# Cross attention of a Perceiver layer with the scores transposed: keys on the rows, four heads a group

**Profile.** One profiled execution on the slowest core, in us unless ns is written; L12 is line 12 of the kernel. 1 busy time (PEld: TensorE's weight loads), 2 busy tenths in 40 slices (PEclk: granted clock), 3 DMA queues, 4 the chain that ended last, 5 costly groups with the idle time before them and its releaser, 6 DMA issues.

```text
span 916.1 us, 16004 instructions
## 1 busy us (share of the span) xinstructions
PE 890.0 (97%) x5978; PEld 832.9 (91%) x5978; DVE 526.3 (57%) x1068; ACT 441.4 (48%) x999; POOL 126.3 (14%) x51
## 2 busy tenths in 40 slices
PE   6999999999999999999999999999999999999878
PEld 5899999999999999999999999999999998888778
DVE  7655555555555555565556555555555555688875
ACT  5544544444444544454445444554454444655542
POOL 6600030002200130004000400040000002380000
PEclk9999999999999999999999999999999999999999
DMA  7200020002000100010001000010004001040000
GB/s 244 73 1 1 1 72 1 1 1 73 0 0 0 72 0 0 0 72 0 0 0 66 6 0 0 12 59 0 0 0 138 1 1 47 27 147 1 2 1 24
DMA packets 14193, 26.17 MB, mean 29 GB/s; under 512 B 2760, under 2 KB 12240, under 8 KB 13136
## 3 DMA queue, kind: packets, MB, share of 16 engines
q1 hardware_dynamic: 11504, 25.18, 8.0%
q10 hardware_dynamic: 2656, 0.53, 0.3%
HBM read 25.18 MB, written 0.52 MB: 28 GB/s over the span
## 4 chain that ended last, share of the span: by engine, by line
PE 91%; DVE 6%; ACT 2%; issue 1%; DMA 0%; DVEq 0%
PE ps L1047 31%; PE ps L1140 21%; PE ps L1142 11%; PE ps L1032 10%; PE ps L967 6%; PE ps L1038 3%; PE ps L1062 3%; PE ps L1022 2%; PE ps L1055 2%; DVE heads L882 1%; PE ps L1343 1%; DVE xn L658 1%; DVE fp L814 1%; PE ps L1161 0%; DVE att L874 0%
## 5 line engine op out<-in xcount | busy, mean ns | idle before, releaser
L1047 PE MATMUL ps<-ctxT,qp 128*128 128x400 f32 (+1 forms) x1536 | 333.9, 358 | 0.2
L1140 PE MATMUL ps<-ctxs,probsT 128*128 (+2 forms) x832 | 309.5, 409 | 0.0
L1047 PEld LDWEIGHTS ps<-ctxT,qp 128*128 128x128 f32 x1536 | 264.1, 189 | 4.9 <-DVE ctxT L700 1.9
L1142 PE MATMUL ps<-ctxs,probsT 128*128 (+2 forms) x832 | 231.9, 279 | 0.0
L707 DVE TENSOR_TENSOR probsT<-ps,probsT 128x512 fp32r<-128x512 f32 (+1 forms) x256 | 150.2, 588 | 126.6 <-ACT probsT L457 125.5
L1140 PEld LDWEIGHTS ps<-ctxs,probsT 128*128 128x128 f32 (+1 forms) x832 | 156.6, 188 | 29.3
L457 ACT ACTIVATE probsT<-ps 128x512 fp32r<-128x512 f32 (+1 forms) x256 | 131.9, 516 | 86.9 <-PE ps L1032 86.1
L1142 PEld LDWEIGHTS ps<-ctxs,probsT 128*128 128x128 f32 (+1 forms) x832 | 157.4, 189 | 0.0
L1032 PE MATMUL ps<-ident,probs 128*128 128x128 f32 (+1 forms) x832 | 132.9, 273 | 2.1 <-issue 1.2
L1032 PEld LDWEIGHTS ps<-ident,probs 128*128 128x128 f32 (+1 forms) x832 | 102.1, 140 | 11.9 <-issue 1.8
L467 ACT ACTIVATE probs<-ps,negmax 128x1200 f32<-128x1200 f32 x64 | 80.8, 1262 | 61.2 <-DVE negmax L728 61.2
(11 more groups left out here) (101 smaller groups left out, 917.0 us busy)
## 6 DMA issues: line engine op xcount, KB each, us to landing
raw<-in_ctx_dram SPq DMA_DIRECT2D x8, 1536.0 KB
WKs<-in_L_xattn_WK_dram SPq DMA_DIRECT2D x4, 256.0 KB, 4.8
WQs<-in_L_xattn_WQ_dram SPq DMA_DIRECT2D x4, 256.0 KB, 6.1
WVs<-in_L_xattn_WV_dram SPq DMA_DIRECT2D x1, 1024.0 KB, 11.9
nat<-in_L_attn_q_w_dram SPq DMA_DIRECT2D x1, 1024.0 KB, 5.5
nat<-in_L_attn_k_w_dram SPq DMA_DIRECT2D x1, 1024.0 KB, 8.0
nat<-in_L_attn_v_w_dram SPq DMA_DIRECT2D x1, 1024.0 KB, 10.4
WOs<-in_L_xattn_WO_dram SPq DMA_DIRECT2D x1, 1024.0 KB, 5.2
```

The lines of the kernel that those rows point to most:

```text
L1047: ins = pe.matmul(ps[:, SC + n, 0:w], qp[:, a, k, :], ctxT[:, c, k, n * CW:n * CW + w], start=(r == 0), stop=(r == len(order) - 1))
L1140: pe.matmul(ps[:, ACC, :], probsT[0:r, 0, j, :], ctxs[0:r, b % 2, j, :, :].rearrange("p a d -> p (a d)"), start=(j == 0), stop=False)
L1142: ins = pe.matmul(ps[:, ACC, 0:D], probsT[0:r, 1, j, :], ctxs[0:r, b % 2, j, 0, :], start=False, stop=(j == NJ - 1))
```

**Timings so far.**

- time, median of 3 runs: 918.66 us (918.6 to 920.24)
- the profiled execution, time: 918.34 us
- its span: 916.1 us
- TensorE matmul (PE) busy: 890.0 us, 97%
- weight loads (PEld) busy: 832.9 us, 91%
- VectorE (DVE) busy: 526.3 us, 57%
- ScalarE (ACT) busy: 441.4 us, 48%
- GpSimd (POOL) busy: 126.3 us, 14%
- chain that ended last: PE 91%, DVE 6%, ACT 2%, issue 1%

**Task.**

```python
# x: (8, 64, 256)   ctx: (8, 1601, 256)   16 heads of 64
def xattn(Q, K, V, WQ, WK, WV, WO, bO):          # Q = layernorm(x), K = V = ctx
    q = (Q @ WQ).reshape(N, ql, 16, 64)
    k = (K @ WK).reshape(N, kl, 16, 64)
    v = (V @ WV).reshape(N, kl, 16, 64)
    compat = einsum('nqhk,nlhk->nhql', q, k) / 8
    weights = softmax(compat, axis=3)
    attn = einsum('nhqk,nkhv->nqhv', weights, v).reshape(N, ql, 1024)
    return attn @ WO + bO
x = x + xattn(layernorm(x), ctx, ctx, ...)
x = x + self_attn(layernorm(x), ...)             # softmax over the query axis
x = x + ffn(layernorm(x), ...)
```

**Change tried.** Scores are computed transposed: the 128 keys of a tile are the rows, and the columns are 256 = 4 heads x 64 queries, so two steps of before are one group (32 groups). Exponentials then come out in the layout that the value product wants, and the transposes of the probabilities go. With keys on the rows:

- the maximum over the keys is a running maximum of DVE over seven banks, two small transposes, a reduction, two transposes that broadcast it, and a copy by ACT; DVE subtracts it from all scores into SBUF (`shift`);
- ACT takes each exponential twice, once rounded to F32R and once in float32; GpSimd subtracts the two (`low_part`);
- GpSimd also adds the probabilities over the key tiles (`add_up`), and a product with ones sums over the rows and broadcasts. The next group's `shift` waits until these sums are done;
- the value product has ctx as the stationary side: 13 tiles x 2 halves x 3 matmuls of 256 columns. Its output is already transposed;
- the product of the queries by WK is done for two batch elements at once, without zero blocks;
- the split context is a single buffer; GpSimd refills it, in three parts, in the first group of each batch element.

All loops are unrolled. The buffers are laid out anew. At the seam, the split of WO and of most heads is done by GpSimd during the last four groups, the transposes of the self-attention weights move from the gap before the first projections into the projections (order q, k, v, then v, q, k), and q2 and kT2 hold half of the tokens.

```diff
+    QW = 4 * DH          # 256
+    NG = NB * NU         # 32 groups
+    ctxs = sb("ctxs", [P, NJ, 2, D], F32R)
+    pr = sb("pr", [P, 2, NJ, QW], F32R)
+    pf = sb("pf", [P, NJ, QW])
...
 # GpSimd
+            def low_part(g, i):
+                pool.wait_ge(exp_done, NBK * g + i + 1)
+                pool.tensor_tensor(pair(pr[:, 1, :, :], i), pair(pf, i), pair(pr[:, 0, :, :], i).bitcast(F32),
+                                   ALU.subtract).then_inc(lo_done, 1)
+            def add_up(g, i):
...
+                pool.wait_ge(sum_step, (NBK - 1) * g + i - 1)
+                if i < NBK - 1:
+                    pool.tensor_tensor(sum2[:], sum2[:], pair(pf, i), ALU.add).then_inc(sum_step, 1)
+                    return
+                pool.tensor_tensor(sum2[0:JR, 0, :], sum2[0:JR, 0, :], pf[0:JR, JF, :], ALU.add).then_inc(sum_step, 1)
+                pool.wait_ge(sum_step, (NBK - 1) * g + i)
+                pool.tensor_tensor(psum_c[:, g % 2, :], sum2[:, 0, :], sum2[:, 1, :], ALU.add).then_inc(sum_ready, 1)
...
+            for g in range(NG):
+                b, u = g // NU, g % NU
+                if b and u == 0:
+                    for i in range(NBK):
+                        low_part(g, i)
+                        if i % 2 == 1:
+                            split(b, i // 2)
+                    for i in range(NBK):
+                        add_up(g, i)
                 else:
+                    for i in range(NBK):
+                        low_part(g, i)
+                        add_up(g, i)
+                if g == NG - 4:
...
+                    pool.tensor_copy(WOp[:, 0, :, :], WOs[:]).then_inc(wo_hi, 1)
+                    pool.wait_ge(wo_hi, 1)
+                    pool.tensor_tensor(WOp[:, 1, :, :], WOs[:], WOp[:, 0, :, :].bitcast(F32), ALU.subtract
+                                       ).then_inc(wo_ready, 1)
+                if g == NG - 3:
...
+                    heads_split(0, 0, 2)
+                    heads_split(1, 2, 4)
+                if g == NG - 2:
+                    heads_split(2, 4, 6)
+                    heads_split(3, 6, 7)
 # ScalarE
+            def exps(g, i):
+                act.wait_ge(shifted, NBK * g + i + 1)
+                if g:
+                    act.wait_ge(av_done, NBK * (g - 1) + i + 1)
+                act.activation(pair(pr[:, 0, :, :], i), pair(pf, i), ACT.Exp, scale=SCALE)
+                act.activation(pair(pf, i), pair(pf, i), ACT.Exp, scale=SCALE).then_inc(exp_done, 1)
 # VectorE
+            def shift(g, i):
+                if i == 0:
+                    dve.wait_ge(mb_ready, g + 1)
+                    if g:
+                        dve.wait_ge(sum_ready, g)
+                rows, w = (P, 2) if i < NBK - 1 else (JR, 1)
+                dve.tensor_tensor(pair(pf, i), s_bank(i), mb[0:rows, :].unsqueeze(1).broadcast_to([rows, w, QW]),
+                                  ALU.subtract).then_inc(shifted, 1)
 # TensorE
-            def probs_transposes(b, t, i, last):
...
-                for r, (k, a, c) in enumerate(order):
-                    ins = pe.matmul(ps[:, SC + n, 0:w], qp[:, a, k, :], ctxT[:, c, k, n * CW:n * CW + w],
-                                    start=(r == 0), stop=(r == len(order) - 1))
+            def scores(g, j):
+                b = g // NU
+                order = [(k, a, c) for k in range(KD) for a, c in ((0, 0), (1, 0), (0, 1))]
+                for r, (k, a, c) in enumerate(order):
+                    ins = pe.matmul(ps[0:keys(j), j // 2, (j % 2) * QW:(j % 2 + 1) * QW], ctxT(b, c, j)[:, k, :],
+                                    qp[:, qp_slot(g), a, k, :], start=(r == 0), stop=(r == len(order) - 1))
...
+            def values(g, k, i):
...
+                    pe.wait_ge(lo_done, NBK * g + i + 1)
+                for j in range(2 * i, min(2 * i + 2, NJ)):
+                    r = keys(j)
+                    for a, c in ((0, 0), (1, 0), (0, 1)):
+                        ins = pe.matmul(ps[:, OB, k * QW:(k + 1) * QW], ctxs[0:r, j, c, k * P:(k + 1) * P],
+                                        pr[0:r, a, j, :], start=(j == 0 and a + c == 0), stop=(j == NJ - 1 and c == 1))
...
+            for g in range(1, NG):
+                s_phase(g)        # scores of g, each pair of tiles behind shift(g-1); sums and WV product of g-2
+                a_phase(g - 1)    # values of g-1; maximum transposes and broadcast of g; WK product of g+1
```

More of the change, by code:

```diff
@@ L46, in perceiver_layer @@
     SCALE = float(DH) ** -0.5
[L47 to L57, removed]
+    assert SQ == DH and 0 < JR < P and NT == 8 and JF == 12 and D == 2 * P and NB == 8
     place = [SBUF_START]
@@ L121, in perceiver_layer @@
     F4 = 4 * NM * D
[L122 to L130, removed]
@@ new lines, in perceiver_layer @@
+    assert 2 * X4 + 2 * W4 <= 4 * 2 * NJ * QW
+    WOs = sb("WOs", [P, NT, D], at=base + 3 * W4)
+    WOp = sb("WOp", [P, 2, NT, D], F32R, at=base + 4 * W4)
+    headsP = [sb("headsP0", [P, NT, TOK], F32R, at=ctxA0_at), sb("headsP1", [P, NT, TOK], F32R, at=ctxA0_at + 2 * W4)]
+    xs = sb("xs", [P, NI, D], at=ctxA0_at + 4 * W4)
+    bo_row = sb("bo_row", [P, D], at=ctxA0_at + 4 * W4 + X4)
+    nat_at = ctxA0_at + 4 * W4 + X4 + 4 * D
+    nat = [sb(f"nat{n}", [P, NT, D], at=nat_at + n * W4) for n in range(3)]
@@ new lines, in perceiver_layer @@
+    xn_at = nat_at + 3 * W4
+    xn = sb("xn", [P, NI, D], at=xn_at)
+    xnT = sb("xnT", [P, 2, KD, TOK], F32R, at=xn_at + X4)
+    wp_at = xn_at + 3 * X4
+    wp = [sb(f"wp{n}", [P, 2, KD, HD], F32R, at=wp_at + 2 * n * W4) for n in range(3)]
+    wp.append(sb("wp3", [P, 2, NT, D], F32R, at=base + 5 * W4))
+    nat.append(sb("nat3", [P, KD, HD], at=base + 7 * W4))
+    att = sb("att", [P, 2, 2 * NT, SQ], at=wp_at + 6 * W4)
+    fp = [sb("fp0", [P, 2, KD, HID], F32R, at=base + 8 * W4),
+          sb("fp1", [P, 2, KD, HID], F32R, at=wp_at + 7 * W4),
+          sb("fp2", [P, 2, NM, D], F32R, at=wp_at + 4 * W4)]
@@ L208, in perceiver_layer, with ct_units, qk_event @@
         FFN_N = 2 * NM
-        PROJ = [(kind, h, n) for h in range(2) for kind, count in (("v", 4), ("q", NT), ("k", NT)) for n in range(count)]
+        def ct_units(g):
+            b, u = g // NU, g % NU
+            if u == 0 and b:
+                return [(b, n) for n in range(UA, NBK)]
+            if u >= NU - 2 and b < NB - 1:
+                return [(b + 1, 2 * (u - NU + 2)), (b + 1, 2 * (u - NU + 2) + 1)]
+            return []
+        def qk_event(g):
+            b, u = g // NU, g % NU
+            return (b // 2) * NU + u if g < NG and b % 2 == 0 else None
@@ L213, in dve_done @@
+        SPLITS = ((0, 6, P, 3), (6, JF, P, 6), (JF, NJ, JR, NBK))
+        PROJ = [(kind, h, n) for h, kinds in ((0, "qkv"), (1, "vqk")) for kind in kinds
+                for n in range(4 if kind == "v" else NT)]
         def dve_done(u):
@@ L301, in _ @@
-            sp.wait_ge(ring_filled, ct_base(NB - 1) + NCT)
-            sp.wait_ge(ctx_ready, NB)
-            sp.wait_ge(av_filled, NT * (NB - 1))
+            sp.dma_start(lb_row[:], row(l_b.rearrange("a n -> (a n)"), D)).then_inc(rows_loaded, 16)
+            sp.dma_start(vb_row[:], row(v_b.rearrange("h a p -> (h a p)"), HD)).then_inc(rows_loaded, 16)
+            with nc.allow_non_contiguous_dma("one column per tile of two heads"):
+                sp.dma_start(qb_col[:], q_b.rearrange("(t h) a p -> (h a p) t", h=2)).then_inc(rows_loaded, 16)
+                sp.dma_start(kb_col[:], k_b.rearrange("(t h) a p -> (h a p) t", h=2)).then_inc(rows_loaded, 16)
@@ new lines, in _ @@
+            for b in range(1, NB):
+                sp.wait_ge(cs_ready, 3 * b)
+                sp.wait_ge(ct_filled, NBK * b)
+                load_raw(b)
+            sp.wait_ge(qk_filled, NG // 2)
+            sp.dma_start(WOs[:], WO.rearrange("(t p) n -> p t n", p=P)).then_inc(wo_loaded, 16)
+            sp.wait_ge(s_filled, NBK * (NG - NU))
+            sp.dma_start(xs[:], x_tok).then_inc(xs_loaded, 16)
+            sp.dma_start(bo_row[:], row(bO, D)).then_inc(xs_loaded, 16)
+            sp.wait_ge(s_filled, NBK * NG)
@@ new lines, in _, with heads_split @@
+            for n in range(3):
+                split(0, n)
+            def heads_split(i, b0, b1):
+                pool.wait_ge(heads_done, NU * b1)
+                lo, hi = b0 * SQ, b1 * SQ
+                pool.tensor_copy(headsP[0][:, :, lo:hi], headsT[:, :, lo:hi]).then_inc(hp_hi, 1)
+                pool.wait_ge(hp_hi, i + 1)
+                pool.tensor_tensor(headsP[1][:, :, lo:hi], headsT[:, :, lo:hi], headsP[0][:, :, lo:hi].bitcast(F32),
+                                   ALU.subtract).then_inc(hp_ready, 1)
@@ L426, in _ @@
             wkT_copy(0)
-            wkT_copy(1)
+            wq_split_hi(0)
             xnT_split_hi(0, 0)
             xnT_split_hi(0, 1)
-            wq_split_hi(0)
+            wkT_copy(1)
+            wq_split_hi(1)
+            table(ACT.Exp, 1)
+            q_copy(0)
+            qk_split_hi(0)
+            q_copy(2)
```

(271 more changed lines are left out.)

853 lines of the change are left out of this document (280 added, 573 removed).

**After the run.** Run time went up by 2.6%.

The changed kernel takes 943.02 us (937.41 to 945.55, four runs) against 918.63 us: ratio 1.0255, 95% interval 1.0205 to 1.0304. It is slower.

What follows compares the result with a forecast made beforehand. TensorE was taken to bound the cross attention, with GpSimd becoming the second bound. From 918.7 us, less 52, plus 25 and 5 of stall and 2 for transposes, gave 899; it predicted 898 us, range 872 to 930.

Steps and rivals of the forecast that it cites:

- The gain: Cross attention: a group needs 21.9 us of TensorE where two steps took 23.5, so 52 us less over 32 groups.
- The rates that it took from the old trace: Cross attention on TensorE: 256-column matmuls cost 0.12 us, so scores and values, 78 each, take 9.3 us each.
- GpSimd's prices: Cross attention: about 1.3 us for 512 columns, some 17 us a group, 10.7 more for the context's split in first groups.
- The way to end slower: GpSimd's small operations cost a fifth more, its loop passes 23 us in every group, about 945 us; slower had chance 0.20.
- some 6 us of slack: First group of a batch element: TensorE has some 6 us of slack against GpSimd's loop of 30 us.
- about 3.5 us of stall a batch element: First group of each batch element: TensorE stalls about 3.5 us, 25 us over seven.
- a GpSimd loop of 30 us: Cross attention: GpSimd's loop takes 30 us in a batch element's first group, 19 to 20 in most groups.
- 2 us for shift and exponential: Cross attention: about 2 us of shift and exponential come before GpSimd's next work.
- the splits of WO and heads: At the seam, where WO and the heads are split too: 5 us more of stall.
- the moved transposes: Self-attention weights' transposes, now among the projections, where DVE already paces: perhaps 2 us more.

**Why the prediction was wrong.**

**The main cause.** The kernel is slower because the split of each new context stands in GpSimd's queue, in the first group of a batch element, ahead of the sums that release the next group's shift. GpSimd's chain there is 28 us with hardly a gap, TensorE waits, and seven such groups cost 70 us together (30.0 to 34.2 us each, an ordinary group 21.8), of a kernel that takes 943.0 us against 918.6. With the split's work left out six of those groups took 20.9 to 22.3 us (the seventh met a stall of another kind), and the kernel 867.9. With the same split on ScalarE and VectorE it took 896.1, which is faster than before (ratio 0.976).

**The gain was right.** The prediction said that a group needs 21.9 us of TensorE, where two steps had taken 23.5 with their share of the context's transposes, and that 52 us go over the kernel. Ordinary groups measured 21.8 us, 87.3 for four, where a batch element had taken 94.8 (23.7 for two steps): 7.5 us a batch element, nearly 60 in all. The rates that it took from the old trace (256 columns in 0.12 us) held.

**GpSimd's prices were right.** It put an operation of 512 columns at 1.3 us; it took 1.30. It put the split at 10.7 us; the chain shows 10.9 (1.42 + 3.51, the same again, 0.35 + 0.73). The way to end slower that it named, small operations a fifth dearer and 945 us, gives almost the measured time for a reason that did not occur; that nearness is chance.

**The step that failed** was "TensorE has some 6 us of slack there, so I expect about 3.5 us of stall a batch element". The measured excess of a first group was 8 us in odd and 12 in even batch elements, 70 us instead of 25. The 3.5 does not even follow from the prediction's own terms: a GpSimd loop of 30 us, a group of 21.9 and 6 us of slack leave 2. Slack means here the time for which TensorE can go on without the late result. Three things were missed.

- *The slack was counted to the wrong instruction.* It was taken up to the first scores behind the values, which need one shift. In even batch elements the WK product for two batch elements stands in the middle of the value phase and waits for two shifts, so TensorE stopped there for 8.20 us with 33 matmuls queued behind it, whose last low part had been done at 242.35 us, 9.7 us before. In odd ones the wait before the first scores was 3.74 us, about what was forecast. But the context's transposes right behind them needed five shifts, which take VectorE 3.09 us in all, and the group held more waits: for low parts (0.81), for those shifts (0.74 to 0.87) and for the maximum (0.2 to 0.9). An engine takes its queue in order, so slack ends at the first entry that waits.
- *GpSimd began later than assumed.* The first exponential writes a buffer that the first pair of the values' second half still reads. So it started at 320.67 us, and GpSimd at 321.9, 3.8 us after the maximum's broadcast (317.85 to 318.07), where the prediction had 2 us for shift and exponential.
- *The clock.* Behind each stall the granted clock was half: in the changed kernel 0.51 between 350 and 357 us.

```profile
330.00:350.00 20.00, 15.03 (x123) 14.45 (x122) 5.46 (x8) 0.39 (x1) 19.14 (x16) 1.00 0.23 82
350.00:357.00 7.00, 5.64 (x26) 5.12 (x28) 4.58 (x8) 6.40 (x13) 5.17 (x5) 0.51 0.01 2
```

(stretch: us, then PE, PEld, DVE, ACT, POOL busy, granted clock, DMA share, GB/s.) That is 1.2 GHz, its lower level, and it followed 3.74 us of idle. Keeping TensorE occupied through the stalls with matmuls that nobody reads brought the clock from 0.958 to 0.987 and the kernel to 934.7 us. By the groups that filling gave 2.4 to 2.6 us back in an even and at most 0.7 in an odd batch element, about 10 of the 70 us. Of the other 60, some 50 are idle time. The remaining 10 are half-clock work in the odd batch elements, and to remove it gained nothing, since TensorE came sooner to waits for VectorE and ScalarE. The Trainium skill, page "TensorE: Matmul & The Clock Gate", Part 1, says that the clock is gated by how busy TensorE has lately been; the trace agrees, in that the clock fell behind stalls and stayed up where the same stalls were filled.

**The seam.** The prediction gave 5 us for the splits of WO and heads and 2 for the moved transposes. GpSimd works without a pause of over 0.1 us from the last context split to 806.7 us, and the last value product waited for low parts:

```profile
802.41 0.98 PE L1060 MATMUL ps<-pr,ctxs 128*128 128x256 f32 x6 [1.48 <-POOL pr L397]
804.87 1.65 PE L1060 MATMUL ps<-pr,ctxs 128*128 128x256 f32 x6 [1.48 <-POOL pr L397]
```

That is 5 to 9 us with the half clock behind it. It is not shown to be the seam's splits alone. From the last maximum transpose to the last value matmul the changed kernel takes 34.0 us. With the context's split moved to ScalarE and VectorE it takes 25.9, although GpSimd still does the seam's splits there, and 25.9 again with those moved as well; the totals of these two (896.1 and 893.4) differ by less than their scatter. In the first of them GpSimd had no context to split, and it could catch up while TensorE stood still for 8.8 us at another wait. So the seam's splits cost the changed kernel this much only on top of a GpSimd that was already behind.

The moved transposes did not lengthen the end. This is the last value matmul of the old kernel, whose cross attention thus ends at 784.4 us and not at about 776:

```profile
784.09 0.28 PE L1142 MATMUL ps<-ctxs,probsT 65*128 65x256 f32 x1
```

From there to the end of the span the old kernel takes 131.8 us, and the changed one, from 813.9 to 943.8, takes 129.8. Of the span, 916.1 - 58 (31 groups at 23.7 - 21.8) + 70 + 9 - 2 makes 935; some 9 us of the 943.8 are not assigned. Part may be that the last group has no scores beside it: even with all splits moved, GpSimd's alternating low parts and sums stood on the chain there for 14.6 us (742.9 to 757.5). No run tests this.

**What to carry to other kernels.**

When work moves to an engine that had been idle, add up its worst group and not its mean: GpSimd was 68% busy here and still set the time, since 11 us of extra work fell in one group of four, in its queue ahead of what everybody waited for. Slack is counted in the waiting engine's own order, up to the first queued instruction that needs the late result. A stall of TensorE can be followed by half-clock work, but price that from the work done at half clock only, because the part that falls into the idle time costs nothing, and neither does work behind which the engine would wait anyway.

**What the runs showed of the hardware that was not expected.**

VectorE operations with two inputs in SBUF were held up while GpSimd ran back to back. The maximum of two SBUF halves (128x256) took from 0.41 to 3.37 us in the changed kernel:

```profile
L729 DVE TENSOR_TENSOR m<-m x32: 414/776/3374, 32.8 to 779.2; 128x256 f32<-128x256 f32 x32
```

The four additions of a bias (128x256 each, both inputs in SBUF) took 0.41 us each in the changed kernel, but together 11 us in the kernel without the split, 9.5 with TensorE's stalls filled and 8.4 with the split on ScalarE and VectorE. In these three GpSimd was in its row of 1.25 us operations (674 to 683 us in the first of them), and the first addition alone took 6.5, 5.0 and 4.0 us. Each time it ended 0.3 us after the end of the last operation (L411 or L412) before GpSimd paused, for 0.08 us, to wait for its own sum. The later additions took 0.9 to 2.6 us each.

It is not enough that GpSimd is in such a row: in the changed kernel it was too (752.4 to 763.0 us), and there the additions went through and GpSimd was held. One of its sums, 1.3 us elsewhere, took 2.97 us while VectorE did the four additions and the maximum without a pause (756.3 to 758.0 us):

```profile
756.20 2.97 POOL L409 TENSOR_TENSOR sum<-sum,pf 128x512 f32<-128x512 f32 x1
```

So in these traces whichever engine was ahead kept the other out through several operations of its own. VectorE's subtractions that read PSUM beside the same GpSimd work stayed at 0.69 us. The Trainium skill, page "SBUF — State Buffer", section "SBUF: two separate sides", says that a VectorE operation with two SBUF inputs and a GpSimd operation that reads SBUF exclude each other for a whole instruction. The trace agrees that they exclude each other, and shows more than one instruction's length: 6.5 us against 1.25. No run here took the additions away, so what they cost each kernel is read from the traces alone.
